# Second layer of a two-layer mixture of experts: a quarter of the tokens dense, the rest scattered into slot order

## The edit

The first four of the 16 token columns (512 tokens) go densely through all eight experts of the second layer and are added to the residual from PSUM. The other 1536 tokens need 31 tiles of slots instead of 39. For them the permutation is gone: each row of 128 numbers, with its pair number as number 129, is scattered into its slots in a DRAM buffer, whose unused slots are filled in advance, and each tile is read from there by a plain DMA into a ring of eight. In the tiles the gate and up matrices are the moving side, read in place by an expert number that PE loads; the gated result is transposed on PE for the down product. The output rows are scattered as before, the row numbers taken from the 129th number.

```diff
-LNT = (NT, (TOPK * NTOK + E * (P - 1)) // P)
+DN = TT // 4
+LNT = (NT, (TOPK * (NTOK - DN * P) + E * (P - 1)) // P)
+FROM = (0, DN)
...
+R2I, R2G, R2H, R2Y = 8, 3, 3, 4
+N2 = LNT[1]
...
+        xslots = nc.dram_tensor("xslots", [N2 * P, D + 1], F32, kind="Internal").ap()
...
-        x1 = sb("x1", [P, TT, D])
+        x1 = sb("x1", [P, TT, D + 1])
...
+        GUd = [[bank[2 * p + g][:, :] for g in range(2)] for p in range(2)]
+        Yd = [bank[b][:, :].rearrange("p (i d) -> p i d", d=D) for b in (4, 6)]
+        XT2, GU2, HT2, Y2 = [bank[b][:, 0:P] for b in (0, 1)], [bank[b][:, :] for b in (2, 3, 4)], [bank[b][:, 0:I] for b in (5, 6)], bank[7][:, 0:D]
...
+            sp.wait_ge(s_fid, 2)
+            xsv = xslots.rearrange("(j p) d -> p j d", p=P)
+            sp.dma_start(xsv[:, :, 0:D], zrow[:].unsqueeze(1).to_broadcast([P, N2, D])).then_inc(s_fill, 16)
+            sp.dma_start(xsv[:, :, D:D + 1].bitcast(U32), fid[:].unsqueeze(2), allow_slow_non_contiguous=True).then_inc(s_fill, 16)
...
-            sp.wait_ge(s_x1[1], 4)
-            sp.dma_start(xrows[1].rearrange("(p i) d -> p i d", i=TT), x1[:]).then_inc(s_rows[1], 16)
-            sp.wait_ge(s_exp[1], 1)
+            for k in range(TOPK):
+                for q in range(1, 4):
+                    sp.wait_ge(s_disp[k][q], 64)
             sp.wait_ge(s_late, 80)
-            def load2(u, b):
-                def body(e):
-                    at_least(sp, s_y[1], 4 * u + b - 3)
-                    sp.dma_start(r2buf[:, b, :], rec2[:, bass.ds(e, 1), :].rearrange("p a n -> p (a n)"))\
-                        .then_inc(s_wbuf[1][b], 16)
-                load_expert(1, u, b, body)
-            steps(sp, load2, 1, 0)
+            for j in range(N2):
+                if j >= R2I:
+                    sp.wait_ge(s_xtp[1], j - R2I + 1)
+                    sp.wait_ge(s_scat2[(j - R2I) % R2Y], 16 * ((j - R2I) // R2Y + 1))
+                sp.dma_start(xin2[:, j % R2I, :], xslots[j * P:(j + 1) * P, :]).then_inc(s_in2[j % R2I], 16)
...
-            pool.wait_ge(s_used, 2)
-            paired(g)
-            for b in range(3):
-                gather(1, 0, b)
-            def step2(u, b):
-                gather(1, *earlier(1, u, b, -3))
-                scatter(1, *earlier(1, u, b, 2))
-            steps(pool, step2, 1, 2)
+            pool.wait_ge(s_slot, 1)
+            pool.wait_ge(s_x1[1], 4)
+            pool.wait_ge(s_fill, 32)
+            for k in range(TOPK):
+                for i in range(DN, TT):
+                    if i % 4 == 0:
+                        pool.wait_ge(s_id1, TOPK + 1 + k * (i // 4))
+                    c = TOPK * i + k
+                    g.indirect_dma_start(
+                        xslots, bass.IndirectOffsetOnAxis(ap=slotu[:, c:c + 1], axis=0), x1[:, i, :], None)\
+                        .then_inc(s_disp[k][i // 4], 16)
+            for j in range(N2):
+                pool.wait_ge(s_yb, j + 1)
+                pool.wait_ge(s_in2[j % R2I], 16 * (j // R2I + 1))
+                g.indirect_dma_start(
+                    yrows[1], bass.IndirectOffsetOnAxis(ap=xin2[:, j % R2I, D:D + 1].bitcast(U32), axis=0),
+                    yb2[:, j % R2Y, :], None).then_inc(s_scat2[j % R2Y], 16)
...
+            def pair_ids(k, cols):
+                return a.activation(x1[:, cols, D:D + 1].bitcast(I32), pid[:, k, cols].unsqueeze(2), ACT.Copy)
+            pair_ids(0, slice(0, TT)).then_inc(s_id1, 1)
+            for n in range(CH * E):
+                p = n % 2
+                act.wait_ge(s_dg, n + 1)
+                at_least(act, s_dgg, n - 1)
+                a.activation(thd[:, p], GUd[p][0], ACT.Tanh, scale=0.5).then_inc(s_dth, 1)
+                if n in (4, 6, 8):
+                    q = n // 2 - 1
+                    act.wait_ge(s_disp[0][q], 64)
+                    pair_ids(1, quarter(q)).then_inc(s_id1, 1)
+            def loop2(s):
+                if 0 <= s + 2 < N2:
+                    j = s + 2
+                    act.wait_ge(s_xtp[1], j + 1)
+                    at_least(act, s_g, j - R2Y + 1)
+                    a.activation(xT2[:, j % R2Y, :], XT2[j % 2], ACT.Copy).then_inc(s_xts, 1)
+                if 0 <= s - 2 < N2:
+                    j = s - 2
+                    act.wait_ge(s_htp, j + 1)
+                    at_least(act, s_y[1], j - R2H + 1)
+                    a.activation(hT2[:, j % R2H, :], HT2[j % 2], ACT.Copy).then_inc(s_hts, 1)
+                if 0 <= s < N2:
+                    act.wait_ge(s_g, s + 1)
+                    at_least(act, s_gg, s - R2G + 1)
+                    a.activation(th2[:, s % R2G, :], GU2[s % R2G][:, 0:I], ACT.Tanh, scale=0.5).then_inc(s_thg, 1)
+                if 0 <= s - 3 < N2:
+                    j = s - 3
+                    act.wait_ge(s_y[1], j + 1)
+                    if j >= R2Y:
+                        act.wait_ge(s_scat2[j % R2Y], 16 * (j // R2Y))
+                    a.activation(yb2[:, j % R2Y, :], Y2, ACT.Copy).then_inc(s_yb, 1)
+            for s in range(-2, N2 + 3):
+                loop2(s)
...
+            def dense_in(n):
+                e, c, p = n // CH, n % CH, n % 2
+                at_least(pe, s_dhh, n - 1)
+                for g, col in enumerate((GATE, UP)):
+                    ins = t.matmul(GUd[p][g], rec2[:, e, col + c * P:col + (c + 1) * P],
+                                   x1T[:, 0:DN, :].rearrange("p i t -> p (i t)"), start=True, stop=True)
+                ins.then_inc(s_dg, 1)
+            def dense_down(e):
+                pe.wait_ge(s_dhh, CH * (e + 1))
+                at_least(pe, s_dacc, e - 1)
+                for i in range(DN):
+                    for c in range(CH):
+                        ins = t.matmul(Yd[e % 2][:, i, :], hhd[e % 2][:, c, i * P:(i + 1) * P],
+                                       rec2[:, e, DOWN + c * D:DOWN + (c + 1) * D], start=(c == 0), stop=(c == CH - 1))
+                ins.then_inc(s_dy, 1)
             for q in range(4):
                 route_transposes(1, q)
                 route_logits(1, q, router)
+                if q < CH:
+                    dense_in(q)
             route_rank(1)
-            route_perm(1)
-            pe.wait_ge(s_idx[1], 1)
-            def step2(u, b):
-                j = 4 * u + b
-                if active(1, u, b):
-                    v, vb = earlier(1, u, b, -1)
-                    if active(1, v, vb):
-                        in_transposes(1, v, vb, bank[vb % 2])
-                    pe.wait_ge(s_xts[1], j + 1)
-                    pe.wait_ge(s_wbuf[1][b], 16 * (u + 1))
-                    at_least(pe, s_hh, j - 3)
-                    for col in (GATE, UP):
-                        for c in range(CH):
-                            o = col + c * P
-                            ins = t.matmul(bank[4 + b][:, o:o + P], r2buf[:, b, o:o + P], xT2[:, b, :], start=True, stop=True)
-                    ins.then_inc(s_g, 1)
-                if active(1, u, b, 1):
-                    k, kb = earlier(1, u, b, 1)
-                    pe.wait_ge(s_hh, 4 * k + kb + 1)
-                    at_least(pe, s_yb[1], 4 * k + kb - 1)
-                    down(k, kb, 1, bank[2 + kb % 2])
-            in_transposes(1, 0, 0, bank[0])
-            steps(pe, step2, 1, 1)
+            for e in range(1, E):
+                for c in range(CH):
+                    dense_in(CH * e + c)
+                dense_down(e - 1)
+            dense_down(E - 1)
+            pe.wait_ge(s_exp[1], 1)
+            pe.wait_ge(s_dacc, E)
+            expert_of = {0: pe.value_load(expert[1][0:1, 0:1], min_val=0, max_val=E - 1)}
+            def loop2(s):
+                if 0 <= s + 2 < N2:
+                    j = s + 2
+                    pe.wait_ge(s_in2[j % R2I], 16 * (j // R2I + 1))
+                    at_least(pe, s_xts, j - 1)
+                    t.transpose(XT2[j % 2], xin2[:, j % R2I, 0:D], ident[:]).then_inc(s_xtp[1], 1)
+                if 0 <= s < N2:
+                    pe.wait_ge(s_xts, s + 1)
+                    at_least(pe, s_hh, s - R2G + 1)
+                    t.matmul(GU2[s % R2G], xT2[:, s % R2Y, :],
+                             rec2[:, bass.ds(expert_of[s], 1), GATE:GATE + 2 * I].rearrange("p a n -> p (a n)"),
+                             start=True, stop=True).then_inc(s_g, 1)
+                if 0 <= s < N2 - 1:
+                    expert_of[s + 1] = pe.value_load(expert[1][0:1, s + 1:s + 2], min_val=0, max_val=E - 1)
+                if 0 <= s - 2 < N2:
+                    j = s - 2
+                    pe.wait_ge(s_hh, j + 1)
+                    at_least(pe, s_hts, j - 1)
+                    for c in range(CH):
+                        ins = t.transpose(HT2[j % 2][:, c * P:(c + 1) * P], hh2[:, j % R2H, c * P:(c + 1) * P], ident[:])
+                    ins.then_inc(s_htp, 1)
+                if 0 <= s - 3 < N2:
+                    j = s - 3
+                    pe.wait_ge(s_hts, j + 1)
+                    at_least(pe, s_yb, j)
+                    for c in range(CH):
```

(163 more changed lines are left out.)

61 lines of the change are left out of this document (5 added, 56 removed).

## The computation

```python
x = x + _L0_attn_ref(_layernorm(x), ...)      # first layer, experts are mLSTM cells
x = x + _L0_ffn_ref(_layernorm(x), router_w, w_gate, w_up, w_down)

def _L0_ffn_ref(x, router_w, w_gate, w_up, w_down):   # D = 128, H = 256, E = 8
    xt = x.reshape(-1, D)
    topk_vals, topk_idx = jax.lax.top_k(xt @ router_w.T, 2)
    g = jax.nn.sigmoid(topk_vals)
    g = g / (g.sum(axis=-1, keepdims=True) + 1e-10)
    out = jnp.zeros_like(xt)
    for e in range(E):
        ge = jnp.sum(jnp.where(topk_idx == e, g, 0), axis=-1)
        h = jax.nn.silu(xt @ w_gate[e]) * (xt @ w_up[e])
        out = out + ge[:, None] * (h @ w_down[e])
    return out
```

## Where the time went without the edit

| what | value |
|---|---|
| median of 3 runs | 421.63 us (416.9 to 421.71) |
| profiled execution, its time / its span | 417.0 us / 415.2 us |
| busy in the span: PE, DVE, POOL, ACT | 296.6, 264.2, 254.9, 180.1 us |
| granted PE clock, 70 to 270 us (mostly the first layer's tiles) | 0.89 |
| granted PE clock, 270 to 290 us (second routing) | 0.50 |
| granted PE clock, 290 to 300, 300 to 310, 310 to 390 us | 0.58, 0.83, 1.00 |
| PE busy / POOL busy, 330 to 380 us (second layer's tiles) | 34.9 / 38.1 us of 50 |

### One profiled run, no edit

How to read it: one execution, slowest core, us unless ns; L and a number is a source line. 1 busy time by engine, 2 the same in 40 slices (tenths; PEclk the granted TensorE clock), 3 DMA queues, 4 the chain that set the end, 5 groups by cost and what they waited for, 6 DMA issues and landing times. The chain is left out here.

```text
span 415.2 us, 7251 instructions
## 1 busy us (share of the span) xinstructions
PE 296.6 (71%) x1928; PEld 260.3 (63%) x1928; DVE 264.2 (64%) x866; ACT 180.1 (43%) x532; POOL 254.9 (61%) x273
## 2 busy tenths in 40 slices
PE   0929959999999999999999405514686767776600
PEld 0829847798989898888987404413675556555500
DVE  4867964889898888888888349388233233332327
ACT  3606945465565556565654105200344344443400
POOL 4998643668787778778764603121377777777520
PEclk9999988999999999999999555555689999999965
DMA  4494055133434343345430060201456555556344
GB/s 127 161 315 135 13 194 190 40 135 106 161 104 167 104 160 111 141 124 148 123 99 27 28 213 0 101 0 62 152 201 213 191 200 203 207 195 207 126 155 167
DMA packets 27535, 57.15 MB, mean 138 GB/s; under 512 B 5792, under 2 KB 12896, under 8 KB 27248
## 3 DMA queue, kind: packets, MB, share of 16 engines
q1 hardware_dynamic: 21872, 45.41, 30.1%
q0 software_dynamic: 5440, 11.15, 10.3%
q10 hardware_dynamic: 192, 0.23, 0.2%
HBM read 17.39 MB, written 8.72 MB: 63 GB/s over the span
## 5 line engine op out<-in xcount | busy, mean ns | idle before, releaser
L1267 DVE SCALAR_TENSOR_TENSOR wraw<-xn,psum 128x256 f32<-128x256 f32 x39 | 16.4, 421 | 69.1 <-ACT xn L767 69.1
L533 POOL DMA_INDIRECT xg<-xrows,gidx x46 | 46.1, 1001 | 20.7 <-issue 13.5
L557 POOL DMA_INDIRECT xg<-xrows,gi x39 | 37.7, 968 | 27.6 <-issue 11.3
L544 POOL DMA_INDIRECT yrows<-yx,sidx x46 | 46.2, 1004 | 13.7 <-issue 11.2
L582 POOL TENSOR_TENSOR rh<-c2ve,neghalf 128x8 f32<-128x8 f32 x23 | 38.5, 1674 | 25.2 <-DVE c2ve L1227 25.2
L916 PE MATMUL psum<-yx,blocks 128*128 128x256 f32 x184 | 50.9, 400 | 0.6 <-DMA blocks<-rec 0.6
L569 POOL DMA_INDIRECT yrows<-yx,si x39 | 38.5, 987 | 14.1 <-issue 8.0
L1013 PE MATMUL psum<-yx,blocks 128*128 128x128 f32 x312 | 46.4, 295 | 0.0
L1013 PEld LDWEIGHTS psum<-yx,blocks 128*128 128x128 f32 x312 | 40.5, 203 | 2.3 <-issue 0.3
L904 PE MATMUL psum<-ident,xg 128*128 128x128 f32 x39 | 13.2, 339 | 35.2 <-DMA xg<-xrows,gi 35.1
L916 PEld LDWEIGHTS psum<-yx,blocks 128*128 128x128 f32 x184 | 32.5, 197 | 3.6 <-ACT yx L734 1.0
(11 more groups left out here) (184 smaller groups left out, 764.6 us busy)
## 6 DMA issues: line engine op xcount, KB each, us to landing
blocks<-rec SPq DMA_DIRECT2D x39, 384.0 KB, 2.7
blocks<-rec SPq DMA_DIRECT2D x23, 523.0 KB, 3.4
blocks<-yrows SPq DMA_DIRECT2D x8, 512.0 KB, 5.5
blocks<-wd SPq DMA_DIRECT2D x23, 128.0 KB
wraw<-in_L_attn_w_up SPq DMA_DIRECT2D x1, 2048.0 KB, 18.5
x<-in_L_attn_hidden_states SPq DMA_DIRECT2D x4, 256.0 KB, 5.1
rec<-in_L_ffn_w_gate SPq DMA_DIRECT2D x1, 1024.0 KB, 17.2
rec<-in_L_ffn_w_up SPq DMA_DIRECT2D x1, 1024.0 KB, 9.3
```

The lines of the kernel that those rows point to most:

```text
L533: g.indirect_dma_start(xg[:, b, h, :], None, xrows[0], bass.IndirectOffsetOnAxis(ap=gidx[0][:, HV * j + h:HV * j + h + 1], axis=0)).then_i ...
L544: g.indirect_dma_start(yrows[0], bass.IndirectOffsetOnAxis(ap=sidx[0][:, HV * j + h:HV * j + h + 1], axis=0), yx[:, (j + 2) % RY, 0, h * D ...
L557: g.indirect_dma_start(xg2[:, b, :], None, xrows[l], bass.IndirectOffsetOnAxis(ap=gi2[:, b:b + 1], axis=0))\
```

## On the chip

The kernel now needs 2.8% more time.

The kernel went from 419.71 us (median of 10 runs, 416.9 to 421.71) to 431.3 us (median of 10, 428.25 to 434.61): ratio 1.028, 95% interval 1.023 to 1.033. It is slower. The profiled execution's span went from 415.2 to 429.2 us.

| point | before | after | change of the step |
|---|---|---|---|
| first layer's pairs are loaded back | 240.72 | 242.36 | +1.6 |
| second layer's logits are copied | 266.96 | 269.11 | +0.5 |
| first slot tile is transposed | 292.51 | 334.78 | +40.1 |
| last output scatter is issued | 397.28 | 412.92 | -26.6 |
| end | 415.2 | 429.2 | -1.6 |

What follows compares the result with a forecast made beforehand. It took routing delay, the serial dense experts (to about 341 us) and the eight-buffer tile ring (about 76 us) as bounds: loop end near 417, plus a tail of some 16, gives 433. It predicted 438 us, range 417 to 450.

Steps and rivals of the forecast that it cites:

- its sum, 433 us: Whole kernel: tile loop ends near 417 us instead of 397, then a tail of some 16; end 433 instead of 415.
- The ring: Second layer's 31 tiles: each of eight input buffers returns only after its output scatter lands; about 2.45 us a step.
- the way back: Tile loop, input buffer's return: output scatter 2.4 us, reload 2 to 2.7, copies and hand-offs about 1; 5.5 in the step.
- PE's part: Tile loop: PE needs about 1.9 us a tile, added to 5.5 and divided by three steps.
- Tiles: Second layer's tile loop: 31 tiles with a quicker start and the drain make about 76 us, loop ending near 417.
- a free ring: Other side, tile loop: reload hides in the ring, 2.0 us a tile; if adds hide too, about 420 us.
- The dense experts: Between routing and tiles: eight experts in a serial chain, near 7 us each, from about 283 to about 341 us.
- the allowance for hand-offs: Dense stage, each expert: hand-offs included in the near 7 us, beside gate/up 1.9, down 2.1, adds 1.2, gating.
- The dense units between the logits: Second layer's routing: two gate/up units at half clock, nearly 4 us each, slip routing about 5 us; slots near 280.
- The dispatch: Beside the dense experts: 24 scatters of rows into slots, 1.3 us each, finish under the dense stage.
- The tail: After the tile loop: 18 us before, loses a quarter of its combine, some 16 us.

## Afterwards

### Why the prediction was right

The main cause of the slowdown is the ring of eight input buffers in the tile loop. With ten buffers and nothing else changed the kernel took 409.8 us: 21 us less than the change with eight (431.3) and 2.3% less than the kernel before (95% interval 1.6 to 3.0%). What the tiles had to pay back, and with eight buffers did not, is a longer way from the second layer's logits to its first tile: 65.7 us in the change, 25.6 before. With the dense experts left out it was 41.4 us, so of the 40 us some 16 belong to the dispatch through DRAM in place of the permutation, and 24 to the dense experts.

The prediction, 438 us with the range 417 to 450 and a 62% chance of slower, had this mechanism; its sum, 433 us, ended some 4 us later than the profiled execution's 429.2. To get from the sum to the median it added 5 us, where 2 were measured. That the sum came so close is in part luck: the dense stage ended 7 us earlier than forecast, and the tiles took 3 us longer.

- The ring, forecast at 2.45 us a tile. A buffer comes back only when its own output scatter has landed, because the scatter takes its row numbers from that buffer, and when the next rows have been loaded. In the trace of the change a step's transpose and gate/up product come first, 1.3 us, then the down product and 0.75 us to the copy of its result, 0.56 to the scatter, 2.3 to the reload's issue and 2.0 to the next transpose in that buffer: 6.9 us (forecast 7.4, of which the way back, 5.5, was right and PE's part, 1.9, too long), shared by three steps, 2.3 each, and 2.29 us on average between two of the 31 output scatters. In the same trace the queue of SP waits for an output scatter before each of the 23 reloads. The form of the term, eight buffers less the five steps for which a tile holds one, fits both kernels: with eight every third transpose waits, and with ten the same circle over five steps would be 1.4 us each (an estimate), and the pace became PE's 1.63 without a wait. A ring of nine, 1.7 us by the same working, was not run. Tiles were forecast to take 76 us from the end of the dense stage and took 79.
- What a free ring is worth was sized too small. The lines of the prediction (2.45 us a tile with the ring's wait, 2.0 without it, 31 tiles) allow 14 us; ten buffers gave 21. PE's own time was the term that was too long: forecast at 1.9 us a tile, measured 1.63, and 1.59 between two output scatters on average. A lower clock after waits was not in the sum either, and it is part of the 2.29: from 380 to 400 us, at 0.83, six steps between output scatters took 18.1 us, 3.0 each.
- The dense experts, forecast at near 7 us each and an end at 341. Measured are 6.31 us each and an end at 333.8. The chain was the one described (gate/up unit, down products, adds, gating). The down products took 1.95 us instead of 2.1 and the adds 1.1 instead of 1.2, the other parts were as priced, and the allowance for hand-offs was not needed. Of the 7 us, 3 come from the start of the stage, 279.9 us where 283 was forecast.
- The dense units between the logits, forecast at 5 us of delay at half clock. This step failed: the delay was 0.5 us in the trace of the change and 2.1 us in that of the kernel with ten buffers, whose routing is the same code. The extra work raised the clock: from 260 to 270 us it was 0.99 and 0.84 in these two kernels, and 0.50 in the three without dense units there (the kernel before, the change without its dense experts, and the one that sends all tokens through slots). In the trace of the change the logits behind it ran faster: 1.06 us a quarter instead of 1.87. The unit itself took 3.35 us before the clock rose and 1.96 after.
- The dispatch was said to finish under the dense stage. It did: its last scatter was issued at 308.7 us and the tiles began at 334.8. With the dense experts left out the tiles began at 309.9, so 25 us of that stage are bare and the rest hides the dispatch. With all tokens sent through slots instead the kernel took 442.4 us: with a ring of eight the dense stage is costly, but what it replaces, eight tiles at the ring's pace and eight more dispatch scatters, is costlier. With ten buffers this was not run. If its 38 steps between output scatters went from the measured 2.28 to 1.59 us, that kernel would take some 26 us less, near 416 us by this estimate: 6 us over the 409.8, and about 5 of them are lost in its first layer.
- The first layer lost 1.6 us, which the prediction did not have. In the trace a store of rows that the first gathers wait for takes 9.3 us to land instead of 5.2, right behind the filling of the slot buffer, and the first gather leaves 1.8 us later than before. The filling does not account for all such losses: without the dense experts the first gather left at 56.1 us, as before, and the first layer still lost 2.1 us; there that gather's issue took 3.43 us instead of 1.23, and why stays open.
- The tail, forecast at 16 us, took 16.3.

The Trainium skill, page "DMA: Bandwidth & Descriptors", section "Anatomy of one DMA — SWDGE (gpsimd) path", gives 2.0 us plus the bytes over 436,000 per us for a DMA issued from GpSimd. For a tile's 65,536 bytes that is an estimate of 2.15 us; the trace agrees, with a median of 2.2 us from the issue of an output scatter to its landing. By that formula most of it is a fixed cost; whether smaller tiles would shorten the circle was not tried.

The Trainium skill's page "TensorE: Matmul & The Clock Gate", Part 1, describes a gate that passes half or all of the clock pulses according to how busy PE has been. The trace agrees: 0.50 in the thin routing of the kernel before, 0.99 in the same routing with the dense units in it.

### What to carry to other kernels

The depth of a ring is counted in the steps of the software pipeline: subtract the steps for which an item holds its buffer, and what is left must cover the way through DRAM and back (here 6.9 us of circle over three free steps; two more buffers were worth 21 us). When a buffer is released by an output transfer and not by its last reader on an engine, that transfer's landing belongs to the circle, and should be priced before the depth is chosen. A stage that looks like the added cost may be hiding another one; undo it alone before blaming it, as here, where sending its tokens through slots instead made the kernel slower.

### What was not expected of the hardware

In the tile loop with eight buffers PE's clock was 1.00 from 347 to 380 us and 0.83 from 380 to 400, after waits of 2.2 and 2.1 us for the input that ended at 382.31 and 391.25. With ten buffers, without waits, it was 1.00 from 347 to 386 us. Not every such wait was followed by a lower clock: after one of 1.7 us that ended at 348.47 it stayed at 1.00, and in the kernel without the dense experts it was 1.00 from 320 to 340 us, with a wait of 2.0 us that ended at 323.14.

A fill of 3,968 four-byte words, one to each row of the slot buffer, issued right behind a fill of 1,984 KB, took 23.1 us to land, and a plain 1,024 KB store behind it 9.3 us instead of 5.2:

```profile
xrows<-xn SPq DMA_DIRECT2D x1, 1024.0 KB, 9.3
...
xslots<-fid SPq DMA_DIRECT2D x1, 15.5 KB, 23.1
```

The store landed 1.6 to 1.8 us after that fill in all four kernels that have it, whenever it was issued: it took 9.3 us in the change, 5.7 with ten buffers, 6.6 without the dense experts, and 11.7 with the longer fill (26.8 us) of the kernel that sends all tokens through slots, whose first gather left about 5 us later than in the change.
